# First layer norm in two halves of tokens, with bias products, router rows and two fillers moved or removed around the second attention

## The diff under test

The first layer norm is computed for tokens 0 to 127 and 128 to 255 apart: each half has its own PSUM bank for `center` and `var`. ScalarE squares the first half; VectorE copies the second half to SBUF (`cent`) and squares it there. The logarithm, the exponential, the product to `xn` and the first two matmuls (queries) are issued per half. Around it, one filler ahead of the variance goes, and three fillers behind `t1` become one.

In the second attention one of three fillers ahead of `maxima_turned(0)` and the one ahead of `maxima_turned(1)` are taken out. In the tail the products with the second layer's bias (`second_bias`) go from behind the hidden layers to before the token norms, beside a filler fewer, and `router_row(1)` goes ahead of `hidden(1)`.

```diff
@@ TensorE
-            mm(center_ps[:, 0:P], field("l0", "center"), xb[:, :], start=True, stop=False)
+            for s in range(2):
+                mm(center_ps[s][:, 0:HALF], field("l0", "center"), xb[:, HALF * s:HALF * s + HALF], start=True, stop=False)
...
-            mm(center_ps[:, 0:P], wo_s[:, 0, :], oc[:, :], start=False, stop=True).then_inc(center_done, 1)
-            keep_busy(1, bank[4])
-
-            pe.wait_ge(sq_ready, 1)
-            mm(var_ps[:, 0:P], field("l0", "channel_mean"), sq[:, :], start=True, stop=True).then_inc(var_done, 1)
+            for s in range(2):
+                mm(center_ps[s][:, 0:HALF], wo_s[:, 0, :], oc[:, HALF * s:HALF * s + HALF], start=False, stop=True).then_inc(center_done, 1)
+            pe.wait_ge(sq_act, 1)
+            mm(var_ps[0][:, 0:HALF], field("l0", "channel_mean"), sq[:, 0:HALF], start=True, stop=True).then_inc(var_done, 1)
+            pe.wait_ge(sq_dve, 1)
+            mm(var_ps[1][:, 0:HALF], field("l0", "channel_mean"), sq[:, HALF:P], start=True, stop=True).then_inc(var_done, 1)
             pe.wait_ge(wo_s_ready, 1)
             for s in range(2):
                 last = mm(t1_ps[s][:, 0:128], oc[:, 128 * s:128 * s + 128], wo_s[:, 1, :], start=False, stop=True)
             last.then_inc(t1_done, 1)
-            keep_busy(3, bank[4])
-
+            keep_busy(1, bank[6])
 
             pe.wait_ge(l1_loaded, 16)
-            pe.wait_ge(xn_ready, 1)
-            for b, rows in enumerate(HALVES):
-                mm(q1_ps[b][:, 0:P], field("l1", "wq")[rows, :], xn[rows, :], start=True, stop=True).then_inc(q1_done, 1)
+            for s in range(2):
+                pe.wait_ge(xn_ready, s + 1)
+                for b, rows in enumerate(HALVES):
+                    last = mm(q1_ps[b][:, HALF * s:HALF * s + HALF], field("l1", "wq")[rows, :], xn[rows, HALF * s:HALF * s + HALF],
+                              start=True, stop=True)
+                    if s == 1:
+                        last.then_inc(q1_done, 1)
...
             pe.wait_ge(max_ready, 2)
-            keep_busy(3, bank[S1_BANK[0][1]])
+            keep_busy(2, bank[S1_BANK[0][1]])
             maxima_turned(0)
...
             pe.wait_ge(max_ready, HEADS + 2)
-            keep_busy(1, qm_ps[1])
             maxima_turned(1)
...
             values(1, 3)
-            keep_busy(3, bank[2])
+            pe.wait_ge(ffn_loaded, 16)
+            second_bias(0)
+            keep_busy(2, bank[2])
+            pe.wait_ge(heads_ready, 2)
+            second_bias(1)
             normed(0)
             router_row(0)
             normed(1)
             hidden(0)
+            router_row(1)
             hidden(1)
-            router_row(1)
-            second_bias(0)
-            second_bias(1)
             second_layer(0, 0)
@@ ScalarE
-            act.activation(sq[:, :], center_ps[:, 0:P], ACT.Square).then_inc(sq_ready, 1)
-            act.wait_ge(var_done, 1)
-            act.activation(lnv[:, :], var_ps[:, 0:P], ACT.Ln, bias=field("l0", "eps")).then_inc(lnv_ready, 1)
-            act.wait_ge(lnv_ready, 1)
-            act.activation(rstd[:, :], lnv[:, :], ACT.Exp, scale=-0.5).then_inc(rstd_ready, 1)
+            act.activation(sq[:, 0:HALF], center_ps[0][:, 0:HALF], ACT.Square).then_inc(sq_act, 1)
+            for s in range(2):
+                own = slice(HALF * s, HALF * s + HALF)
+                act.wait_ge(var_done, s + 1)
+                act.activation(lnv[:, own], var_ps[s][:, 0:HALF], ACT.Ln, bias=field("l0", "eps")).then_inc(lnv_ready, 1)
+                act.wait_ge(lnv_ready, s + 1)
+                act.activation(rstd[:, own], lnv[:, own], ACT.Exp, scale=-0.5).then_inc(rstd_ready, 1)
@@ VectorE
-            dve.wait_ge(rstd_ready, 1)
-            dve.tensor_tensor(xn[:, :], center_ps[:, 0:P], rstd[:, :], ALU.mult).then_inc(xn_ready, 1)
+            dve.wait_ge(center_done, 2)
+            dve.tensor_copy(cent[:, :], center_ps[1][:, 0:HALF]).then_inc(cent_ready, 1)
+            dve.wait_ge(cent_ready, 1)
+            dve.tensor_tensor(sq[:, HALF:P], cent[:, :], cent[:, :], ALU.mult).then_inc(sq_dve, 1)
+            for s in range(2):
+                own = slice(HALF * s, HALF * s + HALF)
+                dve.wait_ge(rstd_ready, s + 1)
+                dve.tensor_tensor(xn[:, own], (center_ps[0][:, 0:HALF], cent[:, :])[s], rstd[:, own], ALU.mult).then_inc(xn_ready, 1)
```

More of the change, by code:

```diff
@@ L156, in program @@
         sq = sb("sq", [128, P])
+        cent = sb("cent", [128, HALF])
+        cent_ready = sem("cent_ready")
         lnv = sb("lnv", [128, P])
@@ L212, in program @@
         t1_done, base_ready = sem("t1_done"), sem("base_ready")
-        center_done, sq_ready, var_done = sem("center_done"), sem("sq_ready"), sem("var_done")
+        center_done, sq_act, sq_dve, var_done = sem("center_done"), sem("sq_act"), sem("sq_dve"), sem("var_done")
         lnv_ready, rstd_ready, xn_ready = sem("lnv_ready"), sem("rstd_ready"), sem("xn_ready")
@@ L236, in program @@
         gmean_ps, t1_ps = bank[3], (bank[7], bank[2])
-        center_ps, var_ps = bank[0], bank[1]
+        center_ps, var_ps = (bank[0], bank[1]), (bank[4], bank[3])
         q1_ps, k1_ps, v1_ps = (bank[4], bank[5]), (bank[6], bank[3]), bank[1]
```

## The computation

```python
x = _L0_conv_ref(x, ...)            # deformable attention, group norm, Wo, + x
t = _to_tokens(x)                   # [2, 256, 64]
t = t + _L1_attn_ref(_ln_t(t), Wq, bq, Wk, bk, Wv, bv)   # "first layer norm", 4 heads of 16
t = t + _L1_ffn_ref(_ln_t(t), ..., wr, br, w1, b1, w2, b2)
x = _from_tokens(t, x)

def _ln_t(v, eps=1e-05):
    m = jnp.mean(v, axis=-1, keepdims=True)
    s = jnp.var(v, axis=-1, keepdims=True)
    return (v - m) / jnp.sqrt(s + eps)
# ffn: weights = x @ wr + br; the top k-1 tokens by weight get
# y = (gelu(x @ w1 + b1) @ w2 + b2) * weight, the others 0; then + x (the normed tokens)
```

## Where the time went without the edit

| what | before |
|---|---|
| median of 3 runs (lowest, highest) | 61.66 us (61.64, 63.54) |
| the profiled execution's own time | 62.12 us |
| span of its trace | 60.3 us |
| PE busy | 51.3 us, 85% |
| PEld busy | 36.7 us, 61% |
| DVE busy | 34.4 us, 57% |
| ACT busy | 26.2 us, 43% |
| chain that ended last, by engine | PE 63%, DVE 13%, ACT 12%, issue 5%, POOL 2% |
| fillers (L386) | 33 products, 10.6 us busy |
| mean granted TensorE clock of the span | 1.00 |

### Its profile

The page is one execution under the profiler, slowest core; times in us unless marked ns, Lnnn a source line. Parts: engine busy times, 40 slices in busy tenths (PEclk is TensorE's granted clock), DMA queues, the critical chain, the costliest instruction groups (busy, mean ns, idle before and its releaser), DMA issues.

```text
span 60.3 us, 1918 instructions
## 1 busy us (share of the span) xinstructions
PE 51.3 (85%) x811; PEld 36.7 (61%) x816; DVE 34.4 (57%) x103; ACT 26.2 (43%) x61; POOL 7.1 (12%) x22
## 2 busy tenths in 40 slices
PE   4999978999978398989997786999889999499930
PEld 1345828987844097989956263665548799064920
DVE  1904696763659958322246505519994026999760
ACT  2602895844250736572011244330038496089600
POOL 6897000000000000000000000000000000751000
DMA  0879993575342626502700000000000000000002
GB/s 0 241 201 362 392 416 142 172 201 163 139 137 58 208 96 182 155 11 41 281 16 0 0 0 0 5 5 0 0 0 11 0 0 11 0 0 0 0 4 83
DMA packets 2752, 5.63 MB, mean 93 GB/s; under 512 B 312, under 2 KB 888, under 8 KB 2744
## 3 DMA queue, kind: packets, MB, share of 16 engines
q1 hardware_dynamic: 2168, 4.27, 22.2%
q10 hardware_dynamic: 576, 1.25, 6.0%
HBM read 5.39 MB, written 0.13 MB: 91 GB/s over the span
## 4 chain that ended last, share of the span: by engine, by line
PE 63%; DVE 13%; ACT 12%; issue 5%; POOL 2%; DVEq 0%; POOLq 0%; ACTq 0%
PE psum L386 8%; PE psum L422 7%; PE psum L523 7%; PE psum L494 5%; ACT qk L716 4%; PE psum L608 4%; PE psum L585 4%; PE psum L438 4%; PE psum L619 3%; PE psum L643 2%; PE psum L535 2%; POOL xn2t L369 2%; PE psum L653 2%; PE psum L395 2%; PE psum L598 2%
## 5 line engine op out<-in xcount | busy, mean ns | idle before, releaser
L386 PE MATMUL psum<-idle_bf 128*128 128x512 bf16 (+1 forms) x33 | 10.6, 423 | 1.5 <-POOL idle_bf L348 0.9
L386 PEld LDWEIGHTS psum<-idle_bf 128*128 128x128 bf16 x38 | 3.6, 106 | 5.2 <-issue 2.3
L369 POOL TENSOR_SCALAR xn2t<-t,tmv,trstd 128x64 f32<-128x64 f32 x2 | 1.1, 585 | 45.8 <-ACT trstd L821 45.8
L1000 DVE TENSOR_REDUCE spread<-psum 128x2 f32<-128x512 f32 x8 | 4.9, 685 | 1.4 <-PE psum L585 1.4
L494 PE MATMUL psum<-prblk,taps_t 128*120 128x128 f32 x32 | 4.1, 278 | 1.2 <-ACT prblk L761 1.1
L422 PE MATMUL psum<-qk,xw 128*64 128x64 f32 (+1 forms) x128 | 4.6, 223 | 0.6 <-ACT qk L716 0.6
L814 ACT ACTIVATE pe<-psum 128x512 f32<-128x512 f32 x8 | 4.1, 603 | 2.0 <-PE psum L608 2.0
L422 PEld LDWEIGHTS psum<-qk,xw 128*64 128x64 f32 (+1 forms) x128 | 4.0, 134 | 1.5 <-ACT qk L716 1.1
L494 PEld LDWEIGHTS psum<-prblk,taps_t 128*120 128x120 f32 x32 | 3.7, 183 | 1.9 <-DVE prblk L937 1.9
L619 PEld LDWEIGHTS psum<-v,pe 128*64 128x64 f32 x128 | 3.9, 138 | 0.5 <-issue 0.3
L523 PE MATMUL psum<-wf,xwt 120*64 120x32 f32 x128 | 3.9, 223 | 0.2 <-issue 0.2
(11 more groups left out here) (143 smaller groups left out, 91.0 us busy)
## 6 DMA issues: line engine op xcount, KB each, us to landing
xwt<-x_turned SPq DMA_DIRECT2D x8, 240.0 KB, 2.9
xw<-x_windows SPq DMA_DIRECT2D x2, 480.0 KB, 7.8
xw<-x_windows ACTq DMA_DIRECT2D x2, 480.0 KB, 7.8
pack_ffn<-pack_ffn_dram SPq DMA_DIRECT2D x1, 481.5 KB, 3.5
pack_l<-pack_l_dram SPq DMA_DIRECT2D x1, 322.0 KB, 9.1
pack_l<-pack_l_dram SPq DMA_DIRECT2D x1, 257.0 KB, 2.9
pack_mid<-pack_mid_dram ACTq DMA_DIRECT2D x1, 135.5 KB, 2.6
x<-x_dram ACTq DMA_DIRECT2D x1, 128.0 KB, 2.3
```

Of the source, the lines that this page charges most:

```text
L369: last = pool.tensor_scalar(xn2t[:, s, 0, :], t2[:, s, 0:C], tmv[:, 0, s, 0:1], trstd[:, 0, s:s + 1], ALU.subtract, ALU.mult)
L386: mm(free[:, 0:width], idle_bf[:, :].to_broadcast([128, 128]), idle_bf[:, :].to_broadcast([128, width]), start=True, stop=True)
L1000: dve.tensor_reduce(spread[:, b, :, h, HD], bank[S1_BANK[b][h]][:, :].rearrange("p (s t) -> p s t", s=2), AX.X, ALU.max).then_inc(max_read ...
```

## Timing with the edit

Faster: a run takes 1.2% less time than it did.

Twenty runs of each kernel were taken side by side. The changed kernel has a median of 61.91 us (60.96 to 63.37), the kernel before 62.19 us (61.64 to 64.0). The ratio is 0.9881, with a 95% interval of 0.9846 to 0.9916: some 0.7 us less, within 2%. The ratio leaves out disturbed runs (those over 1.5% above the fastest of the same kernel), while the two medians, which are only 0.28 us apart, take in all twenty. The profiled execution after took 61.13 us, its span is 59.3 us; PE is busy for 51.6 us, DVE 35.0, ACT 26.6, fillers 10.1. The fillers' weight loads went from 38 to 32, so six fillers are gone (some of the products before have no record).

The account below looks back on a forecast made before the run. The prediction took one chain hopping between engines to bound the kernel. Layer norm 0.5, attention 0.2 and tail 0.3 summed to 1.0 us less: 60.65 us, 1.6% less, between 60.1 and 61.2.

Parts of the forecast that it names:

- The layer norm, predicted 0.5 us: First layer norm: halving the columns makes the chain 0.5 us shorter, carried on to the scores.
- ScalarE was to start 0.6 us earlier: Layer norm: the first half leaves centre product, variance product and square sooner, so ScalarE starts about 0.6 us earlier.
- its four instructions: Layer norm: ScalarE's halved logarithms and exponentials, four in 1.4 us where two took 0.9.
- the last `rstd`: Layer norm: the last rstd, after ScalarE's logarithms and exponentials, comes about 0.1 us earlier.
- The last product to `xn`: Layer norm: the second half's product to xn is 0.13 us shorter.
- Half of the query products behind it: Layer norm: only half of the query matmuls stands behind the second product to xn, some 0.25 us.
- The halves of logarithm and exponential: Layer norm: a halved logarithm was estimated at 0.38 us and a halved exponential at 0.31, from 0.47 and 0.42.
- The attention, predicted 0.2 us: Attention: the filler at 45.33 stands between the last row maximum and its turn; its slot, 0.2 us, comes off.
- The removal of one of three fillers ahead of image 0's turn: Attention, first turn: the filler ends before the fourth maximum does, so removing one of three gives nothing.
- The tail, predicted 0.25 to 0.3 us: Tail: VectorE's 0.25 us wait for the second router row goes, and 0.45 us of bias products leave TensorE's path.
- VectorE's own queue: Tail: once the row and bias products move, VectorE's queue limits the gain to 0.25 to 0.3 us.
- The risk named, that the clock falls to 1.2 GHz with six fillers fewer,: Attention: clock drops for a few microseconds, products take twice as long, 63.2 us; slower by over 2% given 0.05.

## Looking back

### Why the prediction was wrong, though its mechanism was mostly right

**What made the kernel faster.** The layer norm in two halves gives 0.56 us, from the first `wo_s` product to the first row maximum (6.26 in place of 6.82 us). A kernel with only that part of the change has the same 6.26. The moves in the tail (bias products and second router row earlier) give 0.23 us. The two fillers taken out of the attention give nothing. Together 0.79 us, which agrees with the measured ratio of 0.988 (0.985 to 0.992), 0.5 to 0.95 us.

**Where the forecast failed.** It was 1.0 us less, to 60.65 us (60.1 to 61.2), and the median is 61.91. Two steps were wrong. The sum had 0.2 us for an attention filler that is off the path, which measured 0. And it started from a level of 61.66 us, where twenty runs have 62.19.

**The layer norm, predicted 0.5 us: 0.56 measured.** The path was right, and the terms nearly so. ScalarE was to start 0.6 us earlier and starts 0.53 earlier; its four instructions were to take 1.4 us in place of 0.9, and take 1.30 in place of 0.92. These two misses cancel in part, so that the last `rstd`, forecast 0.1 us earlier, comes 0.15 earlier. The last product to `xn` is 0.13 us shorter, as said. Half of the query products behind it gave another 0.27, where 0.25 had been said. The halves of logarithm and exponential were put at 0.38 and 0.31 and took 0.37 and 0.31. The gain does not come from ScalarE, which works longer in sum, but from leaving the centre, square and variance steps sooner and from what stands behind the last half. With both squares on ScalarE, in place of one on VectorE, the second variance product ended 0.35 us sooner and the stretch did not move. So neither VectorE's square nor that product is on the path of the second half; ScalarE's queue of logarithm, exponential, logarithm, exponential is.

**The attention, predicted 0.2 us: wrong.** The step that failed was the path. The forecast had the turn of image 1's row maxima on it, so that the slot of the filler ahead of the turn would come off. Taking out both fillers of the attention and nothing else left the stretch from the first row maximum to the first reciprocal at 8.93 us (ratio 1.0006, 0.9944 to 1.0068). The traces show why little could come. The values stand behind the turn in TensorE's stream and need ScalarE's first exponential of image 0 as well. That ends 0.07 us before they start in the kernel before, and 0.06 us after the change, so a turn that ended sooner could give no more than that. The values of the second head start 0.05 us behind the second exponential in both (46.56 after 46.50, 45.79 after 45.74). And the turn's own result is needed only half a microsecond after it is ready. So image 0's exponentials lead here; a run that shortens them was not made.

The turn itself also gained almost nothing. Counted from the last maximum (45.32 before, 44.55 after), its first product starts after 0.24 us with the filler and after 0.15 without; but VectorE, which waits for its last product, starts after 0.88 and 0.87 (46.20 and 45.42). Without the filler the second product starts 0.18 us behind the first, with it 0.11. Why was not tested.

The removal of one of three fillers ahead of image 0's turn was rightly put at nothing, but not for the reason given, that the filler ends before the fourth maximum. With three, the last of them is on record to 43.16 us, past the fourth maximum's end at 42.92, and still the turn's weight load starts 0.05 us behind that end, as it does with two.

**The tail, predicted 0.25 to 0.3 us: 0.23 measured, and half right in cause.** VectorE's wait of 0.25 us for the second router row went away, as said. But the sum left out that the row ahead of the second hidden layer delays that layer. Its two activations start at 55.46, after a wait of 0.16 us, instead of following the first two, and VectorE then stands idle for 0.21 us ahead of the last results, until just after the second layer's last product. So TensorE and ScalarE end the tail, and not VectorE's own queue, as had been said. With the router row put back behind the second hidden layer, the results ended only 0.04 us later, but the last store's issue 0.14 us later, because both stores were ready close together and had to be issued one after the other.

**The level.** The forecast took 61.66 us as the level of the kernel before, the median of three runs. Over twenty runs it is 62.19 us, and the changed kernel's 61.91 lies outside the range. The ratio alone, put on 61.66, would have given 60.9 us, inside it. Of the 1.26 us between forecast and median, 0.53 are this level and 0.2 the attention's term. Some 0.5 us more come from the medians over all twenty runs, which differ by only 0.28 us where the traces differ by 0.79 in the stretches of the change; what the longer executions of the changed kernel spend it on stays open.

The traces show one place where such a shift can come from: the first six microseconds, which no part of the change touches. In the kernel before the three fillers behind the first product took 0.82 us:

```profile
3.66 1.13 PE L395 MATMUL psum<-pack_qk 64*128 64x256 f32 x2
4.72 0.82 PE L386 MATMUL psum<-idle_bf 128*128 128x512 bf16 x3
5.47 0.67 PE L402 MATMUL psum<-x,wqk 128*128 128x256 f32 x2
```

In the kernel that differs only in two fillers of the attention, 36 us later, the same products, on the chain as well, took 1.40 us:

```profile
3.61 1.22 PE L395 MATMUL psum<-pack_qk 64*128 64x256 f32 x2
4.77 1.40 PE L386 MATMUL psum<-idle_bf 128*128 128x512 bf16 x3
6.00 0.60 PE L402 MATMUL psum<-x,wqk 128*128 128x256 f32 x2
```

Its products behind them start 0.53 us later, and the first `wo_s` product on VectorE, just ahead of everything that the change touches, starts at 34.08 in place of 33.62 us. Over seven of the eight profiled kernels that start lies between 33.41 and 34.08 us, and in the eighth (the layer norm's halves alone) at 34.42, while every stretch behind it repeats to 0.03 us for equal code. A spread of 0.7 to 1.0 us ahead of the change is about as large as what the change brings. That this is also what parted the medians of three and of twenty runs is likely, but was not shown, since one execution of each kernel has a trace.

**The risk named, that the clock falls to 1.2 GHz with six fillers fewer,** did not come: after the change the granted clock is 1.00, the level of 2.4 GHz, in every stretch of five microseconds up to 55. It is 0.93 only in the last one, in which TensorE is busy for 1.80 of 4.30 us.

### What to carry to other kernels

Where several engines hand one tile on to each other, cut it in two and count only this: how much sooner the busiest of them starts, and what stands behind the last half; the instructions themselves shrink little (a logarithm from 0.47 to 0.37 us for half the columns). Before counting an instruction's slot as a gain, look what else the next instruction waits for: here the exponential ended within 0.07 us of the values' start, and the slot of 0.2 us gave nothing. After moving an instruction, ask whom it now delays and in which queue the ends meet. For a change of about one per cent, measure stretches from mark to mark in two traces, and take the level from many runs.

### What the runs showed of the hardware

- The early products vary from execution to execution: a 512-column filler took 604 ns on the mean in one trace and 383 ns in another at the same place (4.4 to 6.3 us), with a granted clock recorded as 1.00 in both. The Trainium skill says in "TensorE: Matmul & The Clock Gate", Part 1, that the number of slow products at a kernel's start varies with the run. The traces agree: of the nine such fillers in the first six microseconds, six took over 0.5 us in the one trace and all nine in the other. The shift is 0.6 us here in that one place.
- Neighbouring instructions of an engine overlap: two halves of 0.31 and 0.35 us on ScalarE start 0.21 us apart (35.60 and 35.81), two of 0.29 us on VectorE 0.20 apart. The mean length of one is not what it adds to a queue.
- One filler of 512 columns ahead of the four products that turn the row maxima, started just as the last maximum was there (45.33 against 45.32 us), made the instruction that waits for them only 0.01 us later (0.88 in place of 0.87 us after that maximum). One place, and behind it the values had an exponential to wait for as well.
